# Decays of a selective scan in a ring of three PSUM banks, its convolution folded into the projection, its polynomial on GpSimd, and a new order and new copies in local attention

### Which function is being tuned?

```python
xz = _rmsnorm(x, norm_w) @ W_in
x_proj, z = jnp.split(xz, 2, axis=-1)
xc = silu(causal_depthwise_conv(x_proj, conv_w, conv_b))      # 4 taps
ssm = xc @ W_x
dt_raw, Bp, Cp = ssm[..., 0:1], ssm[..., 1:17], ssm[..., 17:]
dt = softplus(dt_raw * w_dt + b_dt)
A_bar = exp(dt[..., None] * -exp(A_log))
Bx = dt[..., None] * Bp[:, :, None, :] * xc[..., None]
# for every token: h = A_bar * h + Bx;  y = sum(h * Cp, -1)
y = (y + xc * D_param) * silu(z)
x = x + y @ W_out + residual

# local attention, twice two layers: 8 heads of 64, windows of 64
q, k, v = split(shift_token(x) @ wqkv)
q, k = rotary_xpos(l2norm(q) * qs, l2norm(k) * ksc)
sim = q_window @ [k_window_before, k_window].T                # masked
x = x + (softmax(sim) @ [v_window_before, v_window]) @ wo
```

### Which lines change?

In local attention the shifted copies of the values, two GpSimd copies of 1,882 and 1,465 ns for each batch, become two DMAs; and TensorE takes the scores of unit `U + 1` ahead of the side work of unit `U`, not behind it.

In the selective scan (1) the decays are written into a ring of three PSUM banks and read there by the scans; B and C have one bank each (two before), the side work one (two before); (2) the convolution's taps are multiplied into the projection's weights once, so that four matmuls on the tokens give each convolved half, without the projection and its ScalarE copy ahead; (3) five of the steps of the series for log(1+e) leave VectorE; GpSimd does a series one term shorter in six steps (for the first batch VectorE still does it); (4) the row B is spread and copied one step ahead; (5) the gated result goes into a tile of its own, and the side work has other places (at most one item a step, the output projection at step 6, not 2).

```diff
+                for kt in range(4):
+                    taken(sp, ("v", b, kt))
+                sp.dma_start(t["vs"][0:64, b % 2, :, :], t["v"][0:64, b % 2, :, :]).then_inc(s["v_shifted"], 16)
+                sp.dma_start(t["vs"][64:P, b % 2, 1:4, :], t["v"][64:P, b % 2, 0:3, :]).then_inc(s["v_shifted"], 16)
...
-            def shift_values(b):
-
-                for kt in range(4):
-                    taken(pool, ("v", b, kt))
-                if b > 1:
-                    pool.wait_ge(s["pv_done"], START + (b - 1) * UNITS)
-                own(pool.tensor_copy(t["vs"][0:64, b % 2, :, :], t["v"][0:64, b % 2, :, :]))
-                own(pool.tensor_copy(t["vs"][64:P, b % 2, 1:4, :], t["v"][64:P, b % 2, 0:3, :]), s["v_shifted"], b + 1)
...
             for item in FIRST:
                 side(item)
+            scores(0)
             for U in range(BATCH * UNITS + BEHIND):
                 b, u = divmod(U, UNITS)
-                if b < BATCH:
-                    scores(U)
                 if LAG <= U < BATCH * UNITS + LAG:
                     turns(U - LAG)
                 if U >= BEHIND:
                     values(U - BEHIND)
                 if b and b < BATCH and u == BEHIND:
                     side(("out", b - 1))
+                if U + 1 < BATCH * UNITS:
+                    scores(U + 1)
                 if b < BATCH:
                     for item in beside(b, u):
                         side(item)
                     out = ready(act, item)
...
+    RING = 3
+    B_BANK, Y_BANK, SIDE, C_BANK = 3, 4, 6, 7
...
+    SIDE_AT = {0: ("conv", 0, 0), 1: ("conv", 0, 1), 2: ("conv", 1, 0), 3: ("conv", 1, 1), 4: ("rows",), 5: ("u",), 7: ("z", 0), 8: ("z", 1)}
+    OUT_AT = 6
...
+            def series_step(b, n):
+
+                if n == 7:
+                    pool.wait_ge(s["e_ready"], START + b + 2)
+                    pool.wait_ge(s["dt_ready"], START + b)
+                    own(pool.tensor_scalar(series, e, -1.0 / 4, 1.0 / 3, ALU.mult, ALU.add))
+                if n in (8, 10):
+                    own(pool.tensor_tensor(series, series, e, ALU.mult))
+                if n in (9, 11):
+                    own(pool.tensor_scalar(series, series, -1.0 / 2 if n == 9 else 1.0, None, ALU.add))
+                if n == 12:
+                    pool.tensor_tensor(series, series, e, ALU.mult).then_inc(s["series_ready"], 1)
...
+                if b + 1 < BATCH:
+                    series_step(b + 1, n)
...
-                if what == "in":
-                    e = item[2]
-                    mm = pe.matmul(out, t["in_w"][:, e * P:(e + 1) * P], xn[:, b * T:(b + 1) * T], start=True, stop=True)
-                elif what == "conv":
-                    if b == 0:
-                        pe.wait_ge(s["taps_made"], START + 8)
-                        pe.wait_ge(s["pads_set"], START + 3)
-                    taken(pe, ("in", b, item[2]))
-                    for tap in range(4):
-                        mm = pe.matmul(out, t["taps"][:, item[2], tap, :], t["padded"][:, item[2], tap:tap + T], start=(tap == 0), stop=(tap == 3))
+                if what != "conv" or item[3] == 0:
+                    later = ("conv", b, item[2], 1) if what == "conv" else item
+                    pe.wait_ge(s["side_taken"], START + place[later])
+                tokens = xn[:, b * T:(b + 1) * T]
+                if what == "conv":
+                    k, half = item[2:]
+                    for tap in ((3, 2), (1, 0))[half]:
+                        mm = pe.matmul(side_bank[:, 3 - tap:T], t["tap_w"][:, k, tap, :], tokens[:, 0:T - 3 + tap], start=(tap == 3), stop=(tap == 0))
+                    if half == 0:
+                        return
+                elif what == "z":
+                    mm = pe.matmul(side_bank, t["in_w"][:, (2 + item[2]) * P:(3 + item[2]) * P], tokens, start=True, stop=True)
...
-            def picked(G):
+                        mm = pe.matmul(side_bank, t["out_w"][:, half, :], t["y"][:, half, :], start=(half == 0), stop=(half == 1))
+                mm.then_inc(s["side_ready"], 1)
+
+            def picked_b(G):
 
                 b, n = divmod(G, STATES)
                 if n == 0:
                     pe.wait_ge(s["parts_ready"], START + b + 1)
-                pe.wait_ge(s["b_taken"], START + max(G - 1, 0))
-                pe.matmul(ps[:, n % 2, :], t["pickb"][:, n, :], t["parts"][:, b % 2, :], start=True, stop=True).then_inc(s["bc_ready"], 1)
-                pe.wait_ge(s["hc_ready"], START + max(2 * (G - 1), 0))
-                pe.matmul(ps[:, 2 + n % 2, :], t["pickb"][:, STATES + n, :], t["parts"][:, b % 2, :], start=True, stop=True).then_inc(s["bc_ready"], 1)
+                pe.wait_ge(s["b_taken"], START + G)
+                pe.matmul(ps[:, B_BANK, :], t["pickb"][:, n, :], t["parts"][:, b % 2, :], start=True, stop=True).then_inc(s["b_picked"], 1)
+
+            def picked_c(G):
+
+                b, n = divmod(G, STATES)
+                pe.wait_ge(s["hc_ready"], START + 2 * G)
+                pe.matmul(ps[:, C_BANK, :], t["pickb"][:, STATES + n, :], t["parts"][:, b % 2, :], start=True, stop=True).then_inc(s["c_picked"], 1)
...
+            for k in range(2):
+                mm = pe.transpose(ps[:, 0, k * P:(k + 1) * P], t["in_w"][:, k * P:(k + 1) * P], g["ident"][:, :])
+            mm.then_inc(s["turned"], 1)
+            pe.wait_ge(s["taps_made"], START + 8)
+            pe.wait_ge(s["rows_made"], START + 1)
+            for k in range(2):
+                for tap in range(4):
+                    mm = pe.matmul(ps[:, 1 + k, tap * P:(tap + 1) * P], t["in_rows"][:, k, :], t["taps"][:, k, tap, :], start=True, stop=True)
+                mm.then_inc(s["weights_made"], 1)
...
+            picked_b(0)
             for G in range(STEPS):
                 b, n = divmod(G, STATES)
-                picked(G)
+                if G + 1 < STEPS:
+                    picked_b(G + 1)
+                picked_c(G)
...
+            def copied_b(G):
+
+                act.wait_ge(s["b_picked"], START + G + 1)
+                act.wait_ge(s["bx_ready"], START + max(2 * (G - 1), 0))
+                act.activation(t["B"][:, G % 2, :], ps[:, B_BANK, :], ACT.Copy).then_inc(s["b_taken"], 1)
+
             for n in range(STATES):
                 for item in prepared(0, n):
                     take(item)
-            softplus(0)
+                if n == 5:
+                    softplus(0)
             act.wait_ge(s["A_ready"], START + 1)
+            copied_b(0)
             for G in range(STEPS):
                 b, n = divmod(G, STATES)
-                act.wait_ge(s["bc_ready"], START + 2 * G + 1)
-                act.wait_ge(s["bx_ready"], START + max(2 * (G - 1), 0))
-                act.activation(t["B"][:, n % 2, :], ps[:, n % 2, :], ACT.Copy).then_inc(s["b_taken"], 1)
                 if n == 0:
                     act.wait_ge(s["dt_ready"], START + b + 1)
                 for k in range(2):
-                    if G >= 2:
-                        act.wait_ge(s["scanned"], START + 2 * (G - 2) + k + 1)
-                    act.activation(t["decay"][:, n % 2, k, :], t["dt"][:, b % 2, k, :], ACT.Exp, scale=t["A"][:, k, n:n + 1]).then_inc(s["decay_ready"], 1)
+                    act.wait_ge(s["scanned"], START + max(2 * G + k + 1 - RING, 0))
+                    act.activation(ps[:, (2 * G + k) % RING, :], t["dt"][:, b % 2, k, :], ACT.Exp, scale=t["A"][:, k, n:n + 1]).then_inc(s["decay_ready"], 1)
+                if G + 1 < STEPS:
+                    copied_b(G + 1)
                 for item in side_work(b, n):
                     take(item)
-                if n == 7 and b + 1 < BATCH:
+                if n == 6 and b + 1 < BATCH:
...
-                if n == 9:
-                    vec.wait_ge(s["e_ready"], START + b + 2)
-                    own(vec.tensor_scalar(series, e, 1.0 / 5, None, ALU.mult))
-                    own(vec.scalar_tensor_tensor(out=series, in0=series, scalar=-1.0 / 4, in1=e, op0=ALU.add, op1=ALU.mult))
-                if n == 10:
-                    for c in (1.0 / 3, -1.0 / 2):
-                        own(vec.scalar_tensor_tensor(out=series, in0=series, scalar=c, in1=e, op0=ALU.add, op1=ALU.mult))
-                if n == 11:
+                if n == 8 and b == 0:
+                    vec.wait_ge(s["e_ready"], START + 2)
+                    own(vec.tensor_scalar(series, e, -1.0 / 4, 1.0 / 3, ALU.mult, ALU.add))
+                    own(vec.tensor_tensor(series, series, e, ALU.mult))
+                    own(vec.scalar_tensor_tensor(out=series, in0=series, scalar=-1.0 / 2, in1=e, op0=ALU.add, op1=ALU.mult))
                     own(vec.scalar_tensor_tensor(out=series, in0=series, scalar=1.0, in1=e, op0=ALU.add, op1=ALU.mult))
+                if n == 13:
+                    if b:
+                        vec.wait_ge(s["series_ready"], START + b)
                     own(vec.tensor_tensor(series, series, log, ALU.subtract))
-                if n == 12:
```

(51 more changed lines are left out.)

79 lines of the change are left out of this document (30 added, 49 removed).

### Where does the old version spend its time?

One profiled execution on the slowest core, in us unless ns is written; L12 is line 12 of the kernel. 1 busy time (PEld: TensorE's weight loads), 2 busy tenths in 40 slices (PEclk: granted clock), 3 DMA queues, 4 the chain that ended last, 5 costly groups with the idle time before them and its releaser, 6 DMA issues. The chain is left out here.

```text
span 7737.4 us, 121045 instructions
## 1 busy us (share of the span) xinstructions
PE 5852.5 (76%) x45636; PEld 2850.6 (37%) x45838; DVE 4148.7 (54%) x6437; ACT 2938.2 (38%) x6433; POOL 1964.7 (25%) x1790
## 2 busy tenths in 40 slices
PE   5556667786578876666568999978878889688787
PEld 3445351115352222222223545534434334244343
DVE  4333636662437745778854444445455466555554
ACT  1002223463235541443310222246546455365464
POOL 0004142113142201444422001024234011242341
PEclk6557887897788888787787787889989989899898
DMA  1001022212121100000003122111011000110110
GB/s 46 4 28 56 30 62 75 66 42 69 50 66 39 39 17 14 0 0 0 0 7 62 38 49 54 29 43 45 20 53 45 9 6 0 39 45 23 53 45 20
DMA packets 261164, 269.01 MB, mean 35 GB/s; under 512 B 113600, under 2 KB 190656, under 8 KB 258688
## 3 DMA queue, kind: packets, MB, share of 16 engines
q1 hardware_dynamic: 250368, 240.26, 12.0%
q0 software_dynamic: 10240, 21.25, 0.8%
HBM read 122.59 MB, written 71.66 MB: 25 GB/s over the span
## 5 line engine op out<-in xcount | busy, mean ns | idle before, releaser
L2250 PE MATMUL ps<-s_l2b_hc,ident 128*128 128x512 f32 x512 | 362.4, 848 | 331.0 <-DVE s_l2b_hc L2413 331.0
L2198 POOL TENSOR_TENSOR s_l2b_Bx<-s_l2b_du,s_l2b_B 128x512 f32<-128x512 f32 x256 | 406.5, 1609 | 473.9 <-ACT s_l2b_B L2320 410.8
L1827 PE MATMUL ps<-s_l3l_hs,s_l3l_wqk 128*128 128x512 f32 x512 | 330.9, 754 | 223.5 <-DVE s_l3l_prod L1978 156.5
L1954 ACT ACTIVATE s_l3l_probs<-ps,s_l3l_biases,s_l3l_q_inverse 128x128 f32<-128x128 f32 x1024 | 454.1, 458 | 58.1 <-DVE s_l3l_biases L2024 57.8
L2405 DVE TENSOR_TENSOR_SCAN s_l2b_state<-s_l2b_decay,s_l2b_Bx 128x512 f32<-128x512 f32 x256 | 389.8, 1562 | 155.2 <-ACT s_l2b_decay L2326 113.9
L2022 DVE TENSOR_REDUCE s_l3l_negmax<-ps 128x4 f32<-128x512 f32 x256 | 176.5, 690 | 524.3 <-PE ps L1866 524.3
L1057 DVE TENSOR_REDUCE s_L3a_negmax<-ps 128x1 f32<-128x128 f32 (+3 forms) x512 | 236.3, 488 | 362.9 <-PE ps L893 360.6
L1802 POOL TENSOR_TENSOR s_l3l_probs<-s_l3l_probs,s_l3l_inverse 128x512 f32<-128x512 f32 x256 | 266.6, 1042 | 635.4 <-DVE s_l3l_inverse L2004 633.0
L1035 ACT ACTIVATE s_L3a_pt<-ps 128x256 f32<-128x256 f32 (+3 forms) x512 | 195.2, 434 | 529.3 <-PE ps L893 527.5
L638 DVE TENSOR_REDUCE s_L1a_negmax<-ps 128x1 f32<-128x512 f32 x512 | 316.4, 682 | 139.7 <-PE ps L501 139.3
L908 PE MATMUL ps<-ks,s_L3a_qs 40*128 40x256 f32 (+3 forms) x1024 | 359.8, 610 | 31.3 <-DVE s_L3a_kvsq L1072 16.5
(11 more groups left out here) (663 smaller groups left out, 13292.4 us busy)
## 6 DMA issues: line engine op xcount, KB each, us to landing
s_l3l_qk<-s_l3l_rope SPq DMA_DIRECT2D x1024, 64.0 KB
scratch_rope<-s_L3a_rope SPq DMA_DIRECT2D x32, 512.0 KB, 2.8
ks<-scratch_parts SPq DMA_DIRECT2D x384, 32.0 KB
s_L3a_qs<-scratch_rope SPq DMA_DIRECT2D x64, 128.0 KB
ks<-scratch_rope SPq DMA_DIRECT2D x64, 128.0 KB
s_L0e_slots<-scratch_sent SPq DMA_DIRECT2D x16, 396.0 KB, 5.6
s_L1e_slots<-scratch_sent SPq DMA_DIRECT2D x16, 396.0 KB, 6.0
scratch_square<-s_L1a_rows SPq DMA_DIRECT2D x24, 256.0 KB, 3.0
```

Source lines behind the costliest of these rows:

```text
L1827: mm = pe.matmul(out, t["wqk"][:, 2 * e + ab, :], tokens, start=True, stop=True)
L1954: act.activation(t["probs"][:, U % (LAG + 1), k, :], ps[:, U % 2, P * k:P * (k + 1)], ACT.Exp, bias=t["biases"][:, U % (LAG + 1), k:k + 1] ...
L2198: pool.tensor_tensor(t["Bx"][:, n % 2, k, :], t["du"][:, b % 2, k, :], t["B"][:, n % 2, :], ALU.mult).then_inc(s["bx_ready"], 1)
L2250: pe.matmul(ps[:, 4 + k, :], g["ident"][:, :], t["hc"][:, n % 2, k, :], start=(n == 0), stop=(n == STATES - 1)).then_inc(s["summed"], 1)
```

### How long did it take before?

| | |
|---|---|
| median of 3 runs | 7737.04 us (7718.37 to 7741.0) |
| profiled execution | 7739.17 us |
| span of its trace | 7737.4 us |
| busy: PE, DVE, ACT, POOL | 5852.5, 4148.7, 2938.2, 1964.7 us |

### What was expected?

VectorE was taken to set the scan's pace, busy 87 of each batch's 107 us. About 200 us from the scan and 140 from local attention made 340 us less: 7,400 us, range 7,290 to 7,530.

### Faster or slower?

New time over old: 0.9648, so faster.

The changed kernel took 7459.73 us (median of 4 runs, 7450.72 to 7466.72) beside 7732.91 us for the kernel before (median of 4 runs). The ratio is 0.9648, with a 95% interval of 0.9633 to 0.9662: 273 us faster. The forecast of 7,400 us had a range of 7,290 to 7,530 us, in which this time lies; the gain was 273 us where about 340 were expected. The profiled execution took 7450.72 us, with a span of 7449.0 us.

A forecast was written before the change was run, and what follows sets the result against it.

The forecast's parts named there:

- The scans: Selective scan on VectorE: with the decays in PSUM, scans should keep to about 1,224 ns, 256 x 0.34 = 87 us less.
- The series for log(1+e): Selective scan: the series leaves VectorE, about 8 us a batch, 55 us in seven batches.
- The waits: Selective scan: VectorE's waits for decays (114 us) and Bx (40 us) should shrink, 60 of these 154 us counted.
- Bx is shorter: Selective scan: Bx is no longer stretched, one reason given for shorter waits; no size of its own.
- a ring of three banks gives ScalarE little lead: Selective scan: the ring leaves ScalarE only one and a half steps of lead, so only 60 of 154 us counted.
- no activation table would stand before a needed decay for as long: Selective scan, ScalarE: neither softplus nor table holds up a needed decay as long, one reason for shorter waits; not sized alone.
- Local attention: Scores ahead of side work and GpSimd copies off the batch's edge: 5 of 50 us a batch, 28 batches, 140 us.
- The loop: Local attention: scores, maximum, VectorE's products, side projection, next scores; VectorE waits 124 of 350 us for scores, most of it going.
- the copies moved from GpSimd to DMA: Local attention: the GpSimd copies leave the batch's edge; counted within the 140 us, without a size of their own.
- The way to a slower kernel: Selective scan: single banks and GpSimd's series delay VectorE, 3 us a step, 384 us over 128 steps, near 7,780 us; slower 0.03.

### Why was the prediction right, and where its terms were off?

**What made the kernel faster.** The main cause is where the decays lie. Each of the selective scan's 256 scan instructions on VectorE read its decays and its Bx (what each token adds to the state) from SBUF while GpSimd computed the next Bx; now the decays are in PSUM. The mean scan went from 1,562 to 1,211 ns and the longest from 2,277 to 1,225. With everything else of the change kept and only the decays put back into SBUF, the kernel took 7,613 us, about 174 us more than the change by their ratios to the kernel before (0.9863 and 0.9637), and the mean scan was 1,893 ns. What stretched them is read from the trace of the kernel before: the 148 scans that started with GpSimd idle took 1,190 to 1,226 ns, and the 108 that started beside a running GpSimd instruction took 2,052 ns on average, its remaining time and 1,079 to 1,085 ns more in nearly all of them. The product with C, which always had one operand in PSUM, had kept to 653 to 682 ns all along; that row gave the mechanism away before. This is also the rule of the Trainium skill, "SBUF — State Buffer", section "Who interferes with whom": a VectorE instruction with two SBUF inputs contends with a GpSimd instruction that reads SBUF, and one with at most one SBUF input, outside the modes in which VectorE uses two ports (one of them shared with GpSimd), does not. The traces agree for the scans, with a longest of 2,277 ns against 1,225. One cast with a single SBUF input was stretched too, from 417 to 1,289 ns; whether it ran in such a mode no trace here shows.

**The scans, forecast 87 us.** 256 times the difference of the means, 1,562 less 1,211 ns, is 90 us, so this term held. It undersells the placement, though. In the new kernel the same placement is worth 174 us: with the decays back in SBUF 175 scans start beside a running GpSimd instruction, where 108 did before. GpSimd also computes the series there and is busy 553 us of the stage for 405, which fits; the new order without the series was not run with the decays in SBUF.

**The series for log(1+e), forecast 55 us off VectorE.** This is the mis-sized term of the scan. The five steps that left VectorE had taken 56 us, but its busy time in the scan's stage fell by 123 us, of which the scans are 89, so only 35 us are left for everything else. Other instructions of VectorE got longer: the addition on the bf16 parts went from 683 to 2,720 ns (14 us), beside a product of GpSimd's series, and beside multiplications for Bx a cast went from 417 to 1,289 ns (6 us) and two late steps of the series from about 1,220 to 2,170 ns (13 us), while two others got 15 us shorter. GpSimd's series also delayed Bx: VectorE waited 25 us for it, and 1.4 us with the series kept on VectorE. That kernel took the same time as the change (ratio 0.9637 for both, within about 0.003), and its stage was 13 us shorter. So the offload as written was worth nothing measurable. GpSimd's two additions took 2,768 ns each; written as multiply and add they take 1,043 ns, and the wait for Bx fell to 11 us. With that form, and ScalarE's side work taken a step later, GpSimd's series beat VectorE's by 23 us; with the slow form and the same later step it did not (7,429 against 7,433 us).

**The waits, forecast 60 of 154 us.** VectorE's idle time in the stage fell by 52 us: the waits for decays went from 114 to 57 us and for Bx from 40 to 25, and 16 us of a new wait came up. The size held, its reasons only in part. Bx is shorter, as forecast (1,609 to 1,341 ns on average). But the forecast held the gain down to 60 us because a ring of three banks gives ScalarE little lead, and the ring is not the limit: with two banks the kernel took 7,461 us, the same, and the wait for decays was 58 us. It also said that no activation table would stand before a needed decay for as long; but the stage has 70 loads of 1,283 ns, 90 us, where it had 42 and 54 us, because each silu now stands between exponentials. Taking ScalarE's side work one step later shortened the stage by 24 us and left 50 us of the wait for decays. What sets the rest, and how much copying the row B a step ahead or folding the convolution into the projection brought, no run shows.

The scan in sum: 202 us forecast (87, 55 and 60), 175 us in the traces (89, 35 and 52), 167 us with the scan changed alone.

**Local attention, forecast 140 us, 5 us in each of 28 batches.** The two edits alone gave 107 us, 3.8 us a batch. The loop was read rightly: VectorE's wait for scores in the fourth stage went from 124 to 43 us, and TensorE's wait for products over the program from 156 to 29. The forecast missed that the scores of a new batch wait for queries and keys that come by DMA. Moved one place ahead, they reach that wait too early, and TensorE stands 87 us at 28 batch boundaries, 3.1 us each. The new order alone gave only 48 us, and the copies moved from GpSimd to DMA gave 52 us, as much again; they had been mentioned in the forecast without a price of their own. That the DMAs end these waits is read from the trace: the waits last from 2.1 to 4.8 us, but TensorE always starts 1.47 to 1.54 us after the last of these DMAs was issued. How much of the 33 us that were missing they cost is open; no run kept those scores back.

**The way to a slower kernel, named in the forecast.** It was that VectorE's loop would grow by 3 us a step. Single banks for B, C and the side work did not put TensorE or ScalarE into VectorE's loop in a costly way: the step takes 5.3 us where it took 6.7 us. The series on GpSimd did delay Bx, but VectorE's wait for it was 25 us, less than the 40 before.

**In sum.** The scan brought about 35 us less than forecast and local attention 33 us less. Both misses lie on the same side, so the total stayed in the range without large errors that cancel.

### What carries over to other kernels?

When one instruction's maximum is nearly twice its median, look which other engine is running when the long ones start, and set it beside its sisters that differ in where an operand lies; an operand moved to PSUM can be worth more than the work that is moved off the engine. Work given to GpSimd is paid for in what it stretches on VectorE and in what GpSimd then delivers later, so try the cheapest form of each operation and compare with leaving it where it was. When a block is moved ahead in an in-order queue, look for the one instance in each batch that waits for something slower, here a DMA, and treat it apart.

### What did the runs show of the hardware?

- A scan of 128x512 in float32 took 1,190 to 1,225 ns with one operand in PSUM, and up to 2,277 ns (3,304 ns in the new order) with both in SBUF while GpSimd multiplied tiles from SBUF. With both in SBUF and no GpSimd instruction running at its start it took 1,190 to 1,226 ns; otherwise it took what was left of that instruction and about 1,081 ns in nearly all of 108 cases.
- GpSimd's tensor-scalar over 128x1024 float32 took 2,768 ns as a single addition and 1,043 ns as multiply by 1.0 and add.
- VectorE's cast and addition of 32x512 to bf16, 417 and 683 ns alone, took up to 1,443 and 2,725 ns beside GpSimd's work: the cast started with 1,156 to 1,164 ns of a GpSimd multiplication left, the addition with about 2,170. With only 115 to 122 ns left another such cast took its usual 418 ns. A 128x4 multiplication had a mean of 337 ns with GpSimd's value copies and 177 with the copies as DMAs and nothing else changed; in the whole change it was 306 again, and its long ones started beside GpSimd's work on the rotated queries and keys.
- ScalarE's activation table loads took 1,283 ns each, 42 times in the stage of the kernel before and 70 times in that of the change.
- TensorE's granted clock in the scan's stage went from 0.79 to 0.88 when the stage got shorter with nearly the same matmuls (977 and 951 records). TensorE was busy 531 of 851 us and 442 of 676.
